# One transformer layer on one core: weights turned once, a shorter start, the last context moved into the feed stage, the last store in halves

## The chip, the cores and the metric

The kernel runs on one core of a Trainium2 chip. The metric is the time of one execution in device microseconds (us). Five engines of the core work side by side, each through its own queue in order: TensorE (PE: matmuls and transposes, with its weight loads PEld), VectorE (DVE), ScalarE (ACT), GpSimd (POOL) and SyncE (SP), which here issues all DMAs. They wait for each other by semaphores. TensorE runs at 1.2 or 2.4 GHz, as the throttle grants; a granted clock of 1.00 in a row is 2.4 GHz and 0.50 is 1.2 GHz.

## The reference

x is [2, 2048, 256] in float32: 4096 tokens of 256 features. The layer has 16 heads of 16 features and a hidden size of 768.

```
n    = layernorm(x)
q,k,v= n @ W_exp + b_exp                     # W_exp 256x768
s    = q k^T / 4, causal mask                # per batch and head, 2048x2048
x1   = x + softmax(s) v @ W_comp + b_comp
m    = layernorm(x1)
out  = x1 + (silu(m Wg^T) * (m Wu^T)) Wd^T   # Wg, Wu 768x256, Wd 256x768: int32 / 127
```

## The kernel before

**Splits.** TensorE multiplies in a reduced format (fp32r). To keep float32 precision each operand is split in two, a rounded high part and a low part (the value less its high part), and each product is three matmuls: high by high, low by high, high by low. The names end in `_hi` and `_lo`.

**Project** (`project`, L236 to L608) goes over 8 chunks of 512 tokens. A chunk is loaded (`xt`), normalised per token (`xn`), turned by TensorE's transposes so that features lie on partitions (`xT_hi`, `xT_lo`), and multiplied with W_exp: four groups of 128 rows of q and k (`project_qk`), two halves of v (`project_v`). The results go to DRAM (`qk_scratch`, `v_scratch`) and come back as operands of a unit, which is one batch and four heads (`load_unit`). The order of all engines is one list, `SLOTS_OF`: eight slots per chunk, qk 0, qk 1, v 0, qk 2, turn 0, qk 3, turn 1, v 1, where turn is a transpose of the next chunk's x. TensorE does the slot's work, ScalarE takes the high part out of PSUM (or copies v), VectorE takes the low part.

Chunk 0 has its own start. VectorE takes its statistics (L475, L482), POOL makes the inverse deviation (`inverse_deviation`, L369 and L371, a power), VectorE normalises the four tiles of 128 tokens (L489), TensorE waits for all four and then makes eight transposes into two banks (L539). VectorE makes `w_lo` (L505) and then the two `xT_lo` (L494), and the first project_qk waits for all of them. POOL waits for the bias DMA (`b_in`) ahead of its first inverse deviation. VectorE normalises chunk 1 as well (`normalise(1)`) ahead of slot 0; later chunks are normalised by POOL.

From slot 20 on, the row maxima of the first attention unit are made in between: products into a ring of three banks (L188), reduced by VectorE (L206, L209). They need `unit0` loaded (L103).

The feed weights are prepared here too, in three rounds of two chunks (gate, up, down; `W_ROUND` slots 16, 32, 48). SyncE loads 768 KB of int32 (`load_weight`). ScalarE rounds it to a high part (L439, into `kept`) and casts it again to float32 in place (L441). POOL subtracts the one from the other (`weight_rest`, L391, 1536 columns). TensorE turns the high part in three groups of four transposes and the low part in three more (`turn_weights`, L573, slots `W_TURN` = first + 1, 2, 3, 6, 7, 8), and ScalarE copies each bank `w_ps` to its place (`weight_keep`, L448). A bank is turned when the one before is copied. Before the stage ends, TensorE runs eight filling matmuls (`BORDER_FILL`).

**Attend** (`attend`, L610 to L974) goes over 8 units, each over four chunks of 512 query tokens, with 40 steps: scores, exp on ScalarE, mask on POOL, product with v. Each chunk's context is copied (`copy_out`, L785), turned (L902), copied again (L797) and divided by the row sum on POOL (`scale_ctx`: power L733, product L737), and SyncE stores it in `ctx_scratch` (`store_ctx`, L676). In the last unit the first chunk of the feed is prepared in the same steps (`FRONT`). The stage ends with the context of the last chunk: copy, four transposes, copy, power, product, store. All engines meet at the border of a stage.

**Feed** (`feed`, L1027 to L1275) goes over 8 chunks of 512 tokens. TensorE makes six pairs of gate and up products (`gate_up`, L1247, twelve matmuls for a pair), in between turns the next chunk's context (`turn`, L1225, into two banks `turn_ps`) and projects it (L1233), turns the normalised x1, and makes the down projection (`down`, L1258). VectorE adds the residual (L1188), and one DMA of 512 KB stores a chunk (`store`, L1064). SyncE loads the context and x of chunk n + 2 ahead of the store of chunk n (`load`).

## Time and profile before

| what | us |
|---|---|
| median of 3 runs (lowest, highest) | 1177.27 (1175.45, 1180.35) |
| the profiled execution | 1174.09 |
| its span | 1172.10 |
| TensorE busy | 1116.0 (95%) |
| VectorE busy | 905.6 (77%) |
| ScalarE busy | 714.9 (61%) |
| POOL busy | 335.1 (29%) |

The profile is of one execution. Times inside it count from the start of its span. "Idle before" in a row of the order in time is how long the engine had waited ahead of this instruction, with the instruction that ended the wait behind the arrow; x4 means four instructions merged in one row. A matmul's duration holds its way through the pipeline, so the next one starts before it ends; how long matmuls take in a row is read from one start to the next. By stage, the projections end with the filling matmuls at about 136 us, the attention ends at 928.75, and the feed ends with the span.

### The profile page before, as it was taken

To read this page: it belongs to the slowest core of one execution; us is meant where nothing else is said; L and a number is where in the kernel's file an instruction comes from. 1 tells how busy PE (TensorE), PEld (TensorE's weight loads), DVE (VectorE), ACT (ScalarE), POOL (GpSimd) and SP (SyncE) were. 2 spreads that over 40 slices of the span, in tenths; PEclk is the share of its full clock that TensorE was granted. 3 is DMA by queue.
4 is the path that set the end of the run, shared out by engine and by line. 5 is a ranking of instruction groups with operands and counts; after the bars stand their busy time and mean duration, and the time that the engine had idled before them with its cause. 6 is when DMAs were issued, how large, how long until landed. Compare 5 with 4: busy or idle time off the path is not lost. (4 is left out here: it accounts for less than half of the span.)

```text
span 1172.1 us, 19801 instructions
## 1 busy us (share of the span) xinstructions
PE 1116.0 (95%) x7290; PEld 635.0 (54%) x7290; DVE 905.6 (77%) x2276; ACT 714.9 (61%) x949; POOL 335.1 (29%) x425
## 2 busy tenths in 40 slices
PE   5999999999999999999999999999999799999998
PEld 4766644444444444444444444444443388888887
DVE  5688898998899899888899989889983055555553
ACT  4544377777767777786776777678677533222332
POOL 3865242142133213214213321421433311111100
PEclk9999999999999999999999999999999899999999
DMA  5898333034005105201500510342001011111101
GB/s 187 251 283 254 127 69 69 6 61 81 7 17 104 27 2 95 47 6 38 105 7 2 109 38 1 66 76 56 7 10 42 19 44 52 54 54 48 45 18 36
DMA packets 135776, 76.80 MB, mean 66 GB/s; under 512 B 91136, under 2 KB 114688, under 8 KB 135680
## 3 DMA queue, kind: packets, MB, share of 16 engines
q1 hardware_dynamic: 135680, 75.53, 26.0%
q8 instruction: 58, 0.95, 0.3%
q14 instruction: 38, 0.31, 0.1%
HBM read 45.62 MB, written 29.36 MB: 64 GB/s over the span
## 5 line engine op out<-in xcount | busy, mean ns | idle before, releaser
L817 ACT ACTIVATE probs<-score_ps 128x1024 f32<-128x1024 f32 (+3 forms) x640 | 537.2, 894 | 173.0 <-PE score_ps L911 167.7
L209 DVE TENSOR_REDUCE part_max<-ring 128x1 f32<-128x512 f32 x768 | 484.4, 684 | 46.0 <-PE ring L188 41.0
L188 PE MATMUL ring<-qk_sb 48*128 48x512 f32 (+3 forms) x1280 | 401.2, 431 | 18.8 <-DVE part_max L209 6.4
L188 PEld LDWEIGHTS ring<-qk_sb 48*128 48x128 f32 x1280 | 193.1, 184 | 308.5 <-DVE part_max L209 153.4
L931 PE MATMUL out_ps<-probs,v_sb 128*32 128x512 f32 (+3 forms) x2560 | 303.0, 546 | 0.0
L911 PE MATMUL score_ps<-qk_sb 50*128 50x512 f32 (+3 forms) x1280 | 252.0, 392 | 4.0 <-ACT probs L817 3.4
L206 DVE CUSTOM_DVE_ANT_0 unread<-ring,mask 128x384 bf16<-128x384 f32 (+3 forms) x512 | 225.8, 486 | 37.3 <-PE ring L188 36.4
L755 POOL TENSOR_SCALAR_AFFINE_SELECT probs<-probs 128x256 f32<-128x256 f32 x256 | 102.8, 408 | 374.9 <-ACT probs L817 372.1
L911 PEld LDWEIGHTS score_ps<-qk_sb 50*128 50x128 f32 x1280 | 140.3, 186 | 50.1 <-ACT probs L817 42.5
L733 POOL TENSOR_TENSOR inv_sum<-ctx_raw,minus_one 128x16 f32<-128x16 f32 x32 | 93.0, 2906 | 175.3 <-ACT ctx_raw L797 175.3
L1122 ACT ACTIVATE silu<-g_ps 128x512 f32<-128x512 f32 x48 | 28.7, 598 | 123.7 <-PE u_ps L1247 123.7
L931 PEld LDWEIGHTS out_ps<-probs,v_sb 128*32 128x32 f32 x2560 | 50.6, 108 | 75.3 <-issue 66.4
L1175 DVE SCALAR_TENSOR_TENSOR h<-u_ps,silu 128x512 f32<-128x512 f32 x48 | 33.1, 690 | 64.9 <-ACT silu L1122 64.9
L1247 PE MATMUL g_ps<-qk_sb,gu_hi 128*128 128x512 f32 x192 | 69.0, 400 | 5.1 <-PEq L616 5.1
L1247 PE MATMUL u_ps<-qk_sb,gu_hi 128*128 128x512 f32 x192 | 67.4, 392 | 0.0
L1258 PE MATMUL y_ps<-wd_hi,h_hi 128*128 128x256 f32 x192 | 55.3, 288 | 1.4 <-DVE h_lo L1180 1.1
L1258 PE MATMUL y_ps<-wd_hi,h_lo 128*128 128x256 f32 x192 | 53.7, 280 | 0.0
L1258 PE MATMUL y_ps<-wd_lo,h_hi 128*128 128x256 f32 x192 | 53.6, 279 | 0.0
L1180 DVE TENSOR_TENSOR h_lo<-h,h_hi 128x512 fp32r<-128x512 f32 x48 | 37.6, 783 | 18.8 <-ACT h_hi L1126 18.8
L1126 ACT ACTIVATE h_hi<-h 128x512 fp32r<-128x512 f32 x48 | 30.4, 634 | 34.2 <-DVE h L1175 34.2
L426 ACT ACTIVATE qk_sb<-qk_ps,bqk 128x512 fp32r<-128x512 f32 x32 | 22.0, 686 | 41.8 <-PE qk_ps L550 41.8
L1188 DVE SCALAR_TENSOR_TENSOR res<-y_ps,kept 128x512 f32<-128x512 f32 x16 | 11.1, 692 | 42.7 <-PE y_ps L1258 42.7
(121 smaller groups left out, 1106.4 us busy)
## 6 DMA issues: line engine op xcount, KB each, us to landing
qk_sb<-qk_scratch SPq DMA_DIRECT2D x384, 64.0 KB, 2.5
qk_scratch<-qk_sb SPq DMA_DIRECT2D x32, 512.0 KB, 5.4
xt<-in_L_attn_x SPq DMA_DIRECT2D x8, 512.0 KB, 5.9
v_scratch<-v_sb SPq DMA_DIRECT2D x8, 512.0 KB, 5.3
v_sb<-v_scratch SPq DMA_DIRECT2D x32, 128.0 KB, 3.6
ctx_scratch<-ctx_out SPq DMA_DIRECT2D x32, 128.0 KB, 2.0
xr<-in_L_attn_x SPq DMA_DIRECT2D x8, 512.0 KB, 5.1
ctx_now<-ctx_scratch SPq DMA_DIRECT2D x8, 512.0 KB, 4.1
```

The costliest lines, as they stand in the source:

```text
L188: mm = pe.matmul(bank[:, e * n:(e + 1) * n], ops.q(h, ROWS, slice(q_at, q_at + P)), ops.k(h, ROWS, slice(x * CH, x * CH + n)), start=(e == ...
L206: read = dve.tensor_tensor_reduce(self.unread[:, start % RING, here], bank[:, here], self.consts.mask[:, CH - n:CH], 1.0, NEG, ALU.add, AL ...
L209: read = dve.tensor_reduce(to, bank[:, here], AX.X, ALU.max)
L733: pool.tensor_tensor(inv_sum[:], ctx_raw[:, c % 2, :, HD], minus_one[:], ALU.pow).then_inc(inv_done, 1)
L755: pool.affine_select(out=at, in_=at, compare_op=ALU.is_ge, fill=0.0, base=0, pattern=[[0, 2], [1, P]], channel_multiplier=-1).then_inc(pro ...
L817: act.activation(probs[:, n % PRING, :, lo:CH], score_ps[pair][:, :, lo:CH], ACT.Exp, scale=SCALE).then_inc(probs_done, 1)
L911: mm = pe.matmul(score_ps[pair][:, e, lo:CH], ops[b].k(2 * pair + e, ROWSM, slice(jj * P, (jj + 1) * P)), ops[b].q(2 * pair + e, ROWSM, sl ...
L931: mm = pe.matmul(out_ps[VW * h:VW * (h + 1), lo:CH], ops[b].v[:, jj, h, :], probs[:, (PAIRS * j + h // 2) % PRING, h % 2, lo:CH], start=(j ...
L1175: dve.scalar_tensor_tensor(out=h[:, m % HB, :], in0=u_ps[m % 2][:], scalar=W_SCALE, in1=silu[:, m % 2, :], op0=ALU.mult, op1=ALU.mult).the ...
L1180: dve.tensor_tensor(h_lo[:, m, :], h[:, m % HB, :], h_hi[:, m, :].bitcast(F32), ALU.subtract).then_inc(h_lo_done, 1)
L1247: mm = pe.matmul(bank[:], wx[:, which, k, m * P:(m + 1) * P], xx[:, k, :], start=(i == 0), stop=(i == 3 * KD - 1))
L1258: mm = pe.matmul(y_ps[t // 2][:, (t % 2) * D:(t % 2 + 1) * D], hx[:, m, t * P:(t + 1) * P], wx[:, m, :], start=(i == 0), stop=(i == 3 * MF ...
```

## The change

**Weights.** ScalarE casts the int32 weight once, to float32 (`weight_cast`, into `kept`). TensorE turns it once, in three groups per weight (slots first + 1, 3, 6). ScalarE takes the bank out twice: rounded into the high part's place, and, after that, as it is into one of two rooms of 512 columns (`wf_raw`, in the tile `xr` that is free in this stage). POOL subtracts the high part from it, 512 columns at a time, into the low part's place, and its order in a chunk is changed. SyncE may load the next weight once the one before is cast.

**Start.** POOL waits for the bias after the first two inverse deviations. TensorE runs six matmuls of 512 columns on constants and then turns the tiles of chunk 0 one by one, as each is normalised. The first projection takes its terms in another order and waits for each operand by itself. VectorE normalises chunk 1 after its first `qk_low`.

**Border.** The last context's transposes, copy, power, product and store are moved to the head of the feed stage's queues. The attention ends with four filling matmuls.

**End.** The last chunk is stored in two DMAs of 256 KB, each after its half of the result.

```diff
-W_TURN = tuple(first + k for first in W_ROUND for k in (1, 2, 3, 6, 7, 8))
+W_TURN = tuple(first + k for first in W_ROUND for k in (1, 3, 6))
...
-                    sp.wait_ge(wf_turned, 2 * W_BANKS * i)
+                    sp.wait_ge(wf_cast, i)
...
-            def weight_rest(i):
-                pool.wait_ge(wf_cast, i + 1)
-                pool.tensor_tensor(wf, wf, wf_hi, ALU.subtract).then_inc(wf_rest, 1)
+            def weight_rest(q):
+                pool.wait_ge(wf_copied, q + 1)
+                pool.tensor_tensor(weight_room(q, 1), wf_raw[:, q % 2], weight_room(q, 0).bitcast(F32), ALU.subtract).then_inc(wf_rest, 1)
...
-            pool.wait_ge(b_in, 32)
             for n in range(2):
                 inverse_deviation(n)
+            pool.wait_ge(b_in, 32)
             for n in range(NCH):
+                v_out(n, 0)
                 if n in (2, 4, 6):
-                    weight_rest(n // 2 - 1)
-                v_out(n, 0)
+                    weight_rest((n - 2) // 2 * W_BANKS)
                 if n + 2 < NCH:
                     inverse_deviation(n + 2)
                     normalise(n + 2)
+                if n in (2, 4, 6):
+                    weight_rest((n - 2) // 2 * W_BANKS + 1)
                 if n + 1 < NCH:
                     v_out(n, 1)
+                if n in (2, 4, 6):
+                    weight_rest((n - 2) // 2 * W_BANKS + 2)
...
-                act.activation(wf_hi.bitcast(F32R), wf_int, ACT.Copy).then_inc(wf_rounded, 1)
-                act.wait_ge(wf_rounded, i + 1)
-                act.activation(wf, wf_int, ACT.Copy).then_inc(wf_cast, 1)
+                act.activation(wf_turn, wf_int, ACT.Copy).then_inc(wf_cast, 1)
...
                 act.wait_ge(wf_turned, q + 1)
-                act.activation(to[:, r * CH:(r + 1) * CH], w_ps[:], ACT.Copy).then_inc(wf_kept, 1)
+                act.activation(weight_room(q, 0), w_ps[:], ACT.Copy).then_inc(wf_kept, 1)
+                if q >= 2:
+                    act.wait_ge(wf_rest, q - 1)
+                act.wait_ge(wf_kept, q + 1)
+                act.activation(wf_raw[:, q % 2], w_ps[:], ACT.Copy).then_inc(wf_copied, 1)
...
-            normalise(1)
             dve.wait_ge(mask_made, 1)
...
                     qk_low(n, i)
+                    if s == 0:
+                        normalise(1)
...
+            def turn_first():
+                for t in range(CT):
+                    pe.wait_ge(normed, t + 1)
+                    for k in range(KD):
+                        mm = pe.transpose((v_ps if k else t_ps)[:, t * P:(t + 1) * P], xn[:, t, k * P:(k + 1) * P], consts.ident[:])
+                        if t == CT - 1:
+                            mm.then_inc(turned, 1)
...
+            def project_first():
+                for j, (wx, xx) in enumerate(terms):
+                    if j == 0:
+                        pe.wait_ge(w_hi_done, 1)
+                        pe.wait_ge(xT_hi_done, KD)
+                    elif j == 1:
+                        pe.wait_ge(w_lo_done, 1)
+                    else:
+                        pe.wait_ge(xT_lo_done, KD)
+                    for k in range(KD):
+                        mm = pe.matmul(qk_ps[0][:], wx[:, k, 0:P], xx[:, 0, k, :], start=(j + k == 0), stop=(j + k == KD + 1))
+                mm.then_inc(qk_full, 1)
...
-            for k in range(KD):
-                turn(0, k)
-            pe.wait_ge(w_lo_done, 1)
+            pe.wait_ge(k_ones, 1)
+            for i in range(WARM_FILL):
+                pe.matmul(w_ps[:], unit0.qk[:, 1, 0, 0:P], unit0.qk[:, 1, 0, 0:CH], start=True, stop=True)
+            turn_first()
...
# attend: the queues' last entries
-            store_ctx(UG - 1, 1, QC - 1)
-            scale_ctx(2 * UG - 1, QC - 1, ring_start(2 * UG - 1) + last_events)
-            take(2 * UG - 1, ("ctx_rows", QC - 1), ring_start(2 * UG - 1) + last_events)
-            fill(2 * UG - 1, 1, ("ctx_rows", QC - 1), ring_start(2 * UG - 1) + last_events)
+            for i in range(END_FILL):
+                pe.matmul(score_ps[0][:, 0, :], gu_hi[:, 0, i % KD, 0:P], gu_hi[:, 0, i % KD, 0:CH], start=True, stop=True)
...
# feed: SyncE, POOL, ScalarE, TensorE
+            context.store(sp, ctx_scratch, UG - 1, 1, QC - 1)
+            context.scale(pool, 2 * UG - 1, QC - 1)
+            act.activation(context.raw[:, (QC - 1) % 2].rearrange("p n w -> p (n w)"), t_ps[0][:], ACT.Copy
+                           ).then_inc(context.last_copied, 1)
+            for t in range(CT):
+                mm = pe.transpose(t_ps[0][:, t * P:(t + 1) * P], context.turned_back[:, (QC - 1) % 2, t * P:(t + 1) * P], consts.ident[:])
+            mm.then_inc(context.last_full, 1)
...
-            store(NCH - 1)
+            for i in range(2):
+                sp.wait_ge(res_done, (NCH - 1) * 2 + i + 1)
+                toks = out[bass.ds((NCH - 1) * CH + i * (CH // 2), CH // 2), :]
+                sp.dma_start(toks.rearrange("(t p) d -> p t d", p=P), res[:, 2 * i:2 * i + 2, :]).then_inc(stored, 16)
```

The class `Context` holds the tiles and semaphores of the context, which `attend` had as its own, and `scale` and `store` as they were.

## Rows read from the trace of the kernel before

**Rows 1.** Busy time by stretch: length, engines' busy us (instructions), granted clock, DMA, GB/s.
```profile
45.00:134.00 89.00, 83.91 (x454) 58.77 (x453) 72.31 (x200) 40.38 (x62) 46.35 (x38) 1.00 0.77 233
339.00:342.40 3.40, 3.31 (x15) 1.32 (x17) 2.00 (x7) 1.28 (x3) 0.83 (x2) 0.50 0.02 5
929.00:933.00 4.00, 3.80 (x9) 3.06 (x10) 0.00 (x0) 1.28 (x1) 2.36 (x1) 0.51 0.17 37
```

**Rows 2.** Order in time, the start: start, duration, engine, line, instruction, idle before.
```profile
7.20 0.36 DVE L482 BATCH_NORM_AGGREGATE meanvar<-stats 128x2 f32<-128x6 f32 x4
8.59 0.23 POOL L369 TENSOR_SCALAR var_eps<-meanvar 128x4 f32<-128x4 f32 x1 [4.15 <-DMA bv<-in_L_attn_b_exp]
11.28 1.75 DVE L505 TENSOR_TENSOR w_lo<-w,w_hi 128x1536 fp32r<-128x1536 f32 x1
14.12 0.69 DVE L494 TENSOR_TENSOR xT_lo<-v_ps,xT_hi 128x512 fp32r<-128x512 f32 x1
17.87 1.38 DVE L489 TENSOR_SCALAR xn<-xt,meanvar,rstd 128x256 f32<-128x256 f32 x4 [1.48 <-POOL rstd L371]
24.41 0.66 PE L539 MATMUL xT_ps<-ident,xn 128*128 128x128 f32 x4 [0.32 <-DVE xT_lo L494]
```

**Rows 3.** Order in time, a turned group of weights and the subtraction.
```profile
42.36 3.48 POOL L391 TENSOR_TENSOR w<-w,kept 128x1536 f32<-128x1536 f32 x1
42.98 0.66 PE L573 MATMUL w_ps<-ident,kept 128*128 128x128 f32 x4 [0.52 <-ACT gu_hi L448]
43.39 0.48 PE L550 MATMUL qk_ps<-xT_hi,w_hi 128*128 128x512 f32 x1
```

**Rows 4.** Two loads (issue, DMAs to landing) and the instructions that need them.
```profile
L103 SPq DMA_DIRECT2D qk_sb<-qk_scratch x1: 423/423/423, 41.8 to 41.8; - x1
DMA to landing us min/median/max: 3.6/3.6/3.6
45.83 0.33 PE L188 MATMUL ring<-qk_sb 48*128 48x128 f32 x2
62.55 1.30 SPq L329 DMA_DIRECT2D w<-in_L_ffn_w_up  x1
w<-in_L_ffn_w_up SPq DMA_DIRECT2D x1, 768.0 KB, 8.1
70.97 1.48 ACT L439 ACTIVATE kept<-w 128x1536 fp32r<-128x1536 int32 x1
```

**Rows 5.** Order in time, attention to feed; last three lines from the chain of waits.
```profile
905.31 23.44 SPq L676 DMA_DIRECT2D ctx_scratch<-ctx_out  x2
922.68 0.60 ACT L785 ACTIVATE ctxT<-out_ps 128x512 f32<-128x512 f32 x1 [1.10 <-PE out_ps L931]
924.77 2.90 POOL L733 TENSOR_TENSOR inv_sum<-ctx_raw,minus_one 128x16 f32<-128x16 f32 x1 [2.63 <-ACT ctx_raw L797]
929.20 2.90 PE g_ps L1247 x6
932.10 1.85 PE u_ps L1247 x6
934.82 1.40 PE g_ps L1247 x6
```

**Rows 6.** The last store, and DMA issues: queue, count, KB each, us to landing.
```profile
1168.77 0.37 SPq L1064 DMA_DIRECT2D out_x<-res  x1
out_x<-res SPq DMA_DIRECT2D x1, 512.0 KB, 3.0
ctx_scratch<-ctx_out SPq DMA_DIRECT2D x32, 128.0 KB, 2.0
```

**Rows 7.** Order in time, ScalarE: last chunk's context copy of three units in a row.
```profile
239.38 0.61 ACT L785 ACTIVATE ctxT<-out_ps 128x512 f32<-128x512 f32 x1
337.58 0.60 ACT L785 ACTIVATE ctxT<-out_ps 128x512 f32<-128x512 f32 x1
437.28 0.60 ACT L785 ACTIVATE ctxT<-out_ps 128x512 f32<-128x512 f32 x1
```

111 lines of the change are left out of this document (64 added, 47 removed).

## The prediction, made before the changed kernel ran

> **What bounds the kernel now.** I read the busy shares by stretch first, then the order of instructions in the three places that the diff touches, then who each waits for. The projection stage (about 15 to 134 us) is TensorE's: in 45 to 134 it is busy 83.91 of 89 us, VectorE 72.31, POOL 46.35, and the DMA engines have a share of 0.77 [rows 1]. So a transpose taken out there is time won, unless something that comes from another queue then arrives late. Ahead of it nothing is full: it is one chain from the first x tile over VectorE, POOL and ScalarE into the first projections [rows 2]. The attention stage (137 to 922 us) is touched by nothing in the diff but the places of some tiles. Its one loose term is TensorE's clock: in 339.00 to 342.40 the grant is 0.50, so 1.2 instead of 2.4 GHz [rows 1], and the unit that holds this stretch takes 437.28 - 337.58 = 99.70 us where the one ahead takes 337.58 - 239.38 = 98.20 [rows 7]. One such stretch costs 1.5 us. The feed stage is a chain of matmuls that waits for nobody: whatever makes it start earlier makes the kernel end earlier. It starts late and cold: TensorE's last product is done at 922.68, the next useful one is at 929.20, and in 929 to 933 the grant is 0.51 [rows 1, 5].
>
> **The start.** POOL's first var_eps waits 4.15 us for the bias DMA, to 8.59, while the statistics were done at 7.20 + 0.36 = 7.56 [rows 2]. With the bias wait moved behind it, it starts at about 7.6, and all behind it 1.0 earlier: w_lo starts at 10.3 instead of 11.28. It takes 1.75, and then two xT_lo of 0.69 follow. Before, there is a hole of 0.38 ahead of them (11.28 + 1.75 = 13.03 to 13.43), made by the eight transposes that all waited for the last x tile. Now six of the eight lie under the normalising of the tiles and the hole goes. The second xT_lo ends at 10.3 + 1.75 + 1.38 = 13.43 instead of 14.81 [rows 2], 1.4 earlier. Then VectorE sets the pace: statistics, POOL's power, normalise(1). Before, these 1.38 us start at 17.87; now at 17.87 - 1.4 = 16.5. The first qk_low (0.75) now goes into the wait ahead of them. Behind them stand qk_low 0.75, statistics 1.40, qk_low 0.75, xT_lo 0.69. Nothing of that has to wait any more, since the projections are then over 2 us ahead. Sum 16.5 + 1.38 + 0.75 + 1.40 + 0.75 + 0.69 = 21.5, and TensorE's second transpose of chunk 1, which waits for that xT_lo at 24.41 [rows 2], comes 2.9 us earlier. Bounds: 1.0 (POOL's wait alone) and 3.9 (one more, if VectorE's queue took a gap less than I count). The six warming matmuls run on an engine that idles until the first x tile, and cost nothing; whether they warm it hardly matters, as VectorE is the later one at 21.5.
>
> **The weights.** Before, 18 groups of four transposes; now 9. One group takes 43.39 - 42.98 = 0.41 us from its start to the next group's, at most its 0.66 [rows 3]; I take 0.45. At 42.98 a group waited 0.52 for a copy that stood behind the second cast on ScalarE [rows 3]; both cast and group are gone. Together 9 x 0.45 + 0.5 = 4.5 us off TensorE. Ends: 3.7, and 9 x 0.66 + 0.5 = 6.4. ScalarE loses three casts and keeps 18 copies, so it does less. POOL's subtraction of 1536 columns takes 3.48 [rows 3]; a third of it is 1.2, nine make 10.4, as before. The trace has no such subtraction of 512 columns: below 1.2 I see no reason, above it could be the whole 3.48. I take 1.2, as POOL has half of the stage free [rows 1]. The new wait: ScalarE may not copy bank q before POOL is through with bank q - 2. Behind it in ScalarE's queue stand the v and qk copies, and for those TensorE waits. The nearest is the third bank of a round: it is turned five slots behind the first, a slot being at least a six of matmuls of 1.40 [rows 5], so 7 us later, and the first's subtraction takes 1.2.
>
> **What arrives late then.** This is where I chose. SyncE's queue carries the stores and loads of all of that, and the loads of unit 0 follow on chunk 0's stores, so they gain the 2.9 of the start, not what TensorE gains later. (a) The last load of unit 0's first columns is issued at 41.8 and lands after 3.6, at 45.4; TensorE's first ring product follows at 45.83 [rows 4]. Now TensorE would be there at 45.83 - 2.9 - 0.45 - 0.5 = 42.0, the load at 42.5: 0.5 lost, 3.4 ahead. (b) Two groups gone in the rest of the round: 4.3 ahead. The second weight is issued at 62.55 and lands after 8.1, at 70.65; its cast starts at 70.97, so it was only 0.3 in hand [rows 4]. Now the cast could start at 66.7 and the data is there at 67.75: 1.0 lost, 3.3 ahead. The third weight, the same pattern at 105 us, has more in hand. (c) Six groups go after that, 6 x 0.45 = 2.7. TensorE ends the projections 3.3 + 2.7 = 6.0 us earlier. Bounds: 2.9 (all that TensorE gains is handed to the loads) and 2.9 + 6.4 = 9.3.
>
> **The border to the feed.** Off the path go the last context's transpose, its copy, POOL's power of 2.90 that starts at 924.77, the product, and SyncE's issue that ends at 905.31 + 23.44 = 928.75; TensorE starts 0.45 behind that [rows 5]. Now the block ends with ScalarE's copy (922.68 + 0.60 = 923.28) or the four filling matmuls, of some 0.23 us each: to 923.6. With 0.5 for the border the feed starts at 924.1. Its first four transposes take 0.5, so the gate products start at 924.6. Warm, twelve of them take twice 1.40 (a warm six of the next group), 2.8, to 927.4; before, they ended at 932.10 + 1.85 = 933.95 [rows 5]. Gain 6.6. Bounds: cold, 1.0 for the transposes and 2.90 + 1.85 for the products, to 929.8, gain 4.1; and 7.1 if the border costs nothing. The moved context has room: ScalarE's copy at 925, power and product to 929, then POOL's bias addition to about 932; VectorE wants it behind three gate pairs of 2.8 and the output projection, past 933. SyncE's store of it stands ahead of the load of chunk 2, whose data is not wanted for one chunk.
>
> A row and a rule differ here. The row: in the feed's first 4 us, after an idle stretch, the grant is 0.51 [rows 1], and after the change that idle stretch is under 1 us, behind four filling matmuls. The Trainium skill, "TensorE: Matmul & The Clock Gate", section "Part 4: PE-mode transpose", says that transposes do not count as busy time for the clock as other matmuls do. By that, four fillers and then a border with transposes would be one long pause, the products would run at 1.2 GHz, and the sum would have 4.1 in this place instead of 6.6. No row before shows transposes alone ahead of a rise or a fall.
>
> **The end.** The last store of 512 KB is issued at 1168.77 and lands after 3.0 [rows 6]. In halves, the first is issued after the first result and is done before the second. The second carries 256 KB; 128 KB of context land after 2.0 [rows 6], so a third of the way from there to 3.0 is 2.3, gain 0.7. Bounds: 0 and 1.0.
>
> **The sum.** 6.0 + 6.6 + 0.7 = 13.3 us. The profiled execution took 1174.09 (span 1172.10), so it would take 1160.8. The runs shown have a median of 1177.27, 3.2 above it: as much as two more half-clock stretches in the attention. I expect the changed kernel's runs to have as many, so 1177.27 - 13.3 = 1164.0 us.
>
> **Rivals.** *The loads pace the projections.* For it: 0.4 and 0.3 us in hand in (a) and (b). Against it: later weights and columns have more. Then only 2.9 stands there, sum 10.2, 1167.1 us. *The feed starts cold.* For it: the rule above, and the row of 929 to 933. Against it: a gap of under 1 us instead of 5. Sum 10.8, 1166.5 us. *Nothing is late.* Then 2.9 + 4.5 = 7.4 in the projections, sum 14.7, 1162.6 us. *The change doesn't thin out the work*: a subtraction of 512 columns costs POOL all of 3.48, the third bank of each round holds ScalarE and through it TensorE by about 3 us; 13.3 - 9 = 4.3, 1173.0 us. *Slower, by the clock in the attention.* Its grant falls in four such stretches now, at 339, 537, 735 and 892 (the first has its row [rows 1]). TensorE idles a little in every step there, and which of the 32 chunk starts falls cold hangs on when it comes. Each costs 1.5. With 16 more, +24.0, the time is 1188.0; from nine more on it eats the gain. Against it: the unit from 239.38 has the same work as the next and none [rows 7].
>
> **How the numbers follow.** Forecast 0.50, loads pace 0.17, cold feed 0.12, nothing late 0.09, POOL's cost 0.07, slower by the clock 0.05. What a measurement can tell from no change is 0.5%, 5.9 us. The first four are faster by more: 0.88. POOL's cost is within it: 0.07, slower 0.05. The range from 1158.0 to 1170.5 holds the first four with their bounds and one or two half-clock stretches more or less (1.5 each); it leaves out the last two and some of the edges.
>
> **What would show it.** Start: var_eps at 7.6, TensorE's second transpose of chunk 1 near 21.5. Weights: nine groups of transposes, nine subtractions near 1.2, attention starting near 130.5 instead of 136.5, a wait of about 0.5 ahead of the first ring product, and ScalarE's second cast waiting for its DMA. Border: feed 1.5 us behind the last product, grant 1.00 in its first 4 us, six gate products in 1.4. Units of 98.2 or 99.7 us in the attention. End: last issue to span's end 2.7 instead of 3.4. The prediction is wrong if attention units take another time than these two, if ScalarE waits for POOL's subtraction, or if the feed, once it has started, gives back what the border gained.

## The result, and the profile after

| what | before, us | after, us |
|---|---|---|
| median of 20 runs each (lowest, highest) | 1177.79 (1174.03, 1183.79) | 1171.80 (1163.58, 1186.04) |
| the profiled execution | 1174.09 | 1174.62 |
| its span | 1172.10 | 1172.60 |
| mean granted clock of its span | 0.991 | 0.982 |

The ratio is 0.994, with a 95% interval from 0.9919 to 0.996. That is 6.0 us by the medians, where 13.3 were forecast: faster, but by less than half, and 1171.8 lies above the range (1158.0 to 1170.5). The ratios here leave out runs that are over 1.5% above the fastest of their kernel. The profiled execution of after is no faster at all. Two more profiles of the same kernel were therefore taken, and they are read beside it.

One line sums up the attention in each of them: all 32 context copies of ScalarE, with their shortest, median and longest duration in ns and the start of the first and of the last. This is the view of one tile, of before:

```profile
L785 ACT ACTIVATE ctxT<-out_ps x32: 597/606/610, 151.3 to 922.7; 128x512 f32<-128x512 f32 x32
```

of after:

```profile
L804 ACT ACTIVATE ctxT<-out_ps x32: 597/605/607, 150.6 to 930.2; 128x512 f32<-128x512 f32 x32
```

and of the second and of the third profile of after:

```profile
L804 ACT ACTIVATE ctxT<-out_ps x32: 598/605/607, 149.6 to 946.4; 128x512 f32<-128x512 f32 x32
```

```profile
L804 ACT ACTIVATE ctxT<-out_ps x32: 598/604/607, 147.9 to 919.3; 128x512 f32<-128x512 f32 x32
```

Copy to copy, the stage took 771.4 before and 779.6, 796.8 and 771.4 after, with the same instructions. So the time of after splits as follows (each from the order in time; a minus is time gained against the profile of before).

| stretch | forecast | after | second | third |
|---|---|---|---|---|
| up to the filling matmuls ahead of the attention (133.93 before) | -6.0 | -0.75 | -1.7 | -3.4 |
| first to last context copy (771.4) | 0 | +8.2 | +25.5 | 0.0 |
| last context copy to the end of the span (249.4) | -7.3 | -7.1 | -7.0 | -6.8 |
| span | -13.3 | +0.5 | +16.7 | -10.1 |

The rows add up to the last within 0.2. The feed's part came as forecast, the projections gave between an eighth and little over half of theirs, and the attention took back from nothing to 25 us.

That is against a profile of before with a clean draw of its clock. Over the 93 runs of before whose clock is on record, the mean granted clock of the span goes from 0.980 to 0.991, and only six of them reach this profile's 0.991. So a usual run of before is longer in the attention than 771.4 too, and what the attention took back in the medians is less than in these profiles.

**The border.** Busy time of after by stretch (length, then busy us and instructions of TensorE, its weight loads, VectorE, ScalarE and POOL, then granted clock, DMA share, GB/s), the last 5 us ahead of it and its first 4:

```profile
925.00:930.00 5.00, 4.75 (x51) 1.70 (x50) 0.00 (x0) 3.35 (x7) 2.80 (x7) 1.00 0.00 0
932.00:936.00 4.00, 4.00 (x24) 3.38 (x23) 0.30 (x1) 2.89 (x5) 3.04 (x2) 1.00 0.00 0
```

Order in time of after, from the last context copy on:

```profile
930.18 0.60 ACT L804 ACTIVATE ctxT<-out_ps 128x512 f32<-128x512 f32 x1 [1.10 <-PE out_ps L949]
931.54 0.63 PE L1326 MATMUL turn_ps<-ident,ctxT 128*128 128x128 f32 x4 [0.30 <-PEq L654]
932.89 2.90 POOL L1023 TENSOR_TENSOR inv_sum<-ctx_raw,minus_one 128x16 f32<-128x16 f32 x1 [3.25 <-ACT ctx_raw L1186]
```

and its chain of waits (start, duration, what):

```profile
932.17 1.40 PE g_ps L1309 x6
933.57 1.38 PE u_ps L1309 x6
934.95 0.87 PE turn_ps L1287 x8
```

Before, the copy at 922.68 was followed by the end of the first gate pair at 933.95, 11.3 us later, at a clock of 0.51 [rows 1, 5]. Now it is 930.18 to 934.95, 4.8 us. That is 6.5 gained where 6.6 were forecast, with the grant at 1.00 and the six products in 1.40. POOL's power still takes its 2.90, and no chain runs through it.

**The end.** The DMA issues of after:

```profile
out_x<-res SPq DMA_DIRECT2D x2, 256.0 KB, 2.1
```

The halves land after 2.1 where the whole took 3.0 [rows 6]. From the end of VectorE's last result (1169.30 + 0.69 = 1169.99) to the end of the span it is 2.6 us; before, 3.4.

**The projections.** The same view as [rows 1], and a stretch in it that before did not have:

```profile
45.00:134.00 89.00, 80.68 (x416) 56.05 (x415) 72.59 (x200) 36.27 (x57) 47.23 (x42) 0.98 0.75 230
73.30:76.60 3.30, 3.30 (x16) 2.74 (x14) 1.95 (x3) 1.08 (x2) 0.00 (x0) 0.50 1.09 206
```

TensorE works 3.2 us less in these 89 us (80.68 for 83.91) and still ends only 0.75 earlier: it waits for what it did not wait for before. Order in time of after, the three waits, and ScalarE's cast that the last hangs on:

```profile
44.70 0.33 PE L188 MATMUL ring<-qk_sb 48*128 48x128 f32 x2 [0.94 <-DMA qk_sb<-qk_scratch]
59.68 0.49 PE L188 MATMUL ring<-qk_sb 48*128 48x512 f32 x2 [0.96 <-DMA qk_sb<-qk_scratch]
70.95 1.48 ACT L451 ACTIVATE kept<-w 128x1536 f32<-128x1536 int32 x1 [1.88 <-DMA w<-in_L_ffn_w_up]
72.49 0.66 PE L608 MATMUL w_ps<-ident,kept 128*128 128x128 f32 x4 [2.12 <-ACT kept L451]
```

The first and the last were in the forecast, at 0.5 and 1.0; the trace has 0.94 and 2.12, and 0.96 in the middle for the second columns of unit 0. Right behind the 2.12 the clock falls for 3.4 us. POOL's new subtraction is cheap, as forecast:

```profile
121.73 1.30 POOL L399 TENSOR_TENSOR wd_lo<-xr,wd_hi 128x512 fp32r<-128x512 f32 x1
```

**The start.** Order in time of after: POOL is first, then VectorE, then TensorE.

```profile
7.79 0.23 POOL L376 TENSOR_SCALAR var_eps<-meanvar 128x4 f32<-128x4 f32 x1 [3.35 <-DVE meanvar L494]
10.48 1.75 DVE L517 TENSOR_TENSOR w_lo<-w,w_hi 128x1536 fp32r<-128x1536 f32 x1
12.82 0.68 DVE L506 TENSOR_TENSOR xT_lo<-v_ps,xT_hi 128x512 fp32r<-128x512 f32 x1
16.48 0.75 DVE L510 SCALAR_TENSOR_TENSOR qk_sb<-qk_ps,bqk,qk_sb 128x512 fp32r<-128x512 f32 x1 [1.39 <-ACT qk_sb L438]
22.04 0.75 DVE L510 SCALAR_TENSOR_TENSOR qk_sb<-qk_ps,bqk,qk_sb 128x512 fp32r<-128x512 f32 x1 [1.02 <-ACT qk_sb L438]
17.57 0.63 PE L585 MATMUL qk_ps<-xT_lo,w_hi 128*128 128x512 f32 x1
18.00 0.41 PE L594 MATMUL v_ps<-w_hi,xT_hi 128*128 128x256 f32 x1
19.72 0.40 PE L585 MATMUL qk_ps<-xT_hi,w_hi 128*128 128x512 f32 x1
19.95 0.40 PE L585 MATMUL qk_ps<-xT_hi,w_lo 128*128 128x512 f32 x1
23.44 0.66 PE L551 MATMUL xT_ps<-ident,xn 128*128 128x128 f32 x4 [0.34 <-DVE xT_lo L506]
```

Up to the second xT_lo it went as forecast: it ends at 13.50 (forecast 13.43). Then TensorE is the slow one: VectorE waits 1.39 and 1.02 us for ScalarE's copies of its products. TensorE's matmuls of 512 columns stand 0.43 apart at 17.57 (to the next row) and 0.23 apart at 19.72. The clock rises only at 18.7, as before (18.2). The six warming matmuls did not bring it earlier in this execution, and the second transpose of chunk 1 came at 23.44, not at 21.5.

### The profile page after: what moved, and what is told of

Its sections match the earlier page's. It is cut to its first block and busy times, and to the rows that moved or that the text cites. A ratio compares the mean times of both kernels' runs of the same rounds, so it can differ in the third digit from the quotient of the medians.

```text
span 1172.6 us, 19756 instructions
## 1 busy us (share of the span) xinstructions
PE 1124.7 (96%) x7264; PEld 636.0 (54%) x7264; DVE 908.1 (77%) x2276; ACT 711.6 (61%) x946; POOL 335.8 (29%) x431
## 5 line engine op out<-in xcount | busy, mean ns | idle before, releaser
L949 PE MATMUL out_ps<-probs,v_sb 128*32 128x512 f32 (+3 forms) x2560 | 306.6, 552 | 0.0
```

Of the source, the lines that this page charges most:

```text
L949: mm = pe.matmul(out_ps[VW * h:VW * (h + 1), lo:CH], ops[b].v[:, jj, h, :], probs[:, (PAIRS * j + h // 2) % PRING, h % 2, lo:CH], start=(j ...
```

## The experiments

Every ratio is against before, on the same chip. "Fillers at" is the start of the matmuls that fill the border ahead of the attention, so the end of the projections.

### The parts alone

Border and end, start, and weights were each put alone into the kernel before:

```
border_end:   before + Context, its moved steps, END_FILL, last store in halves
start_only:   before + turn_first, project_first, b_in and normalise(1) moved, WARM_FILL
weights_only: before + weight_cast, weight_keep, weight_rest, turn_weights, W_TURN
after_again:  the changed kernel once more
```

> The kernel before with two parts of the change alone: the last context moved into the feed stage with four filling matmuls, and the last store in halves. Theory 1 (these parts keep what was forecast of them, and what is missing is missing in the projections and in the clock): 6.6 + 0.7 = 7.3 us less than before, and in the profile some 4.6 us from the last context copy to the end of the first gate pair. Theory 2 (moving these tiles and the border also changes the attention, by more half-clock stretches): the attention, from its first to its last context copy, is several us longer than the 771.4 of before, and the gain is under 4 us.

> The kernel before with the changed start alone: bias wait moved, six warming matmuls, tiles turned one by one, the first projection's terms in another order, chunk 1 normalised after the first low part. The changed kernel's trace has the second transpose of chunk 1 at 23.44 instead of 24.41. Theory 1 (TensorE's cold clock paces the start, the six warming matmuls don't raise it earlier): 1.0 us won at this place, 1.0 or less at the end of the projections, time 0 to 1 us under before. Theory 2 (the 1.0 is an accident of that execution's clock and the chain of VectorE sets the pace, as forecast): 21.5 in its profile and some 3 us won.

> The kernel before with the feed weights turned once and split by ScalarE and POOL, alone. Theory 1 (the loads on SyncE's queue pace the projections): the nine groups taken out of TensorE, 4 us, reappear as waits ahead of the first ring product and of the second weight's cast, and the filling matmuls that end the projections start at 133 to 134, as before (133.93): time within 1 us of before. Theory 2 (TensorE paces them): they start at 129.5 and the time is 4 to 4.5 us under before.

> The changed kernel once more, unchanged. Theory 1 (which half-clock stretches an execution has depends on where it happens to start against the throttle): the profile has another pattern of them than the first, which had them at 73, 152, 340, 493, 541, 695, 742 and 899 us, and the attention between the first and the last context copy another length than 779.6. Theory 2 (they belong to the kernel): the same places within a few us, and 779 to 780.

| kernel | median (lowest, highest) | ratio, 95% interval | fillers at | attention |
|---|---|---|---|---|
| border_end | 1173.45 (1168.67, 1177.91) | 0.997, 0.9946 to 0.9994 | 134.1 | 774.5 |
| start_only | 1175.93 (1172.86, 1184.96) | 0.9985, 0.9964 to 1.0007 | 133.2 | 774.4 |
| weights_only | 1177.86 (1171.03, 1194.65) | 0.9991, 0.9968 to 1.0014 | 132.9 | 793.3 |
| after_again | 1171.34 (1163.59, 1190.77) | 0.9928, 0.9903 to 0.9952 | 132.2 | 796.8 |

The profile of border_end has the forecast's head of the feed: 4.8 us from the last context copy to the end of the first gate pair, as in after. But from that copy to the end of its span it takes 243.2, so 6.2 less than before and not 7.1. The contexts of its later chunks are turned mostly 30.3 us apart, where before has 30.1. The eight profiles of kernels with this part and its four fillers, beside the three of after, all take 243.2 to 243.7 there: the feed gives back 1.1 to 1.6 of the 7.3 us that its head and its end win. Start_only has the second transpose of chunk 1 at 23.14, 1.3 earlier than before. The fillers of weights_only come 1.0 earlier, just under the 133 to 134 of theory 1, with half-clock stretches at 66 and 97 ahead of them; TensorE waits 1.4 us in all for unit 0's columns there, for which it did not wait before.

The weights part alone shows no gain that can be told from none by the ratio, and its profile has the long attention of after_again. In that one the fourth context copy of a unit and the same copy a unit later stand at 237.67 and 353.29, 115.6 apart where [rows 7] has 98.2. Busy time of after_again by stretch, in that unit and in a later one:

```profile
239.80:287.40 47.60, 47.60 (x212) 21.60 (x211) 30.32 (x65) 21.86 (x29) 11.40 (x15) 0.50 0.33 65
509.40:519.60 10.20, 10.20 (x52) 5.17 (x52) 6.86 (x20) 7.01 (x9) 0.73 (x1) 0.50 0.01 3
```

TensorE is busy all through, at half clock. Before had only stretches of 3.4 in this stage; after has 3.4 and 10.2, and border_end, without the weights part, has a 10.2 as well.

### What the clock takes, over all runs

Each run comes with the mean granted clock of its span. Through the 93 runs of before that these comparisons hold (0.980 to 0.991), the least-squares line is 1167.7 + 751 x (1 - clock) us, and single runs stand 1.0 off it. So a kernel can be set against before at equal clock. Two limits of this line have to be kept in mind. The mean counts the recorded falls alone: those of after are 41 us at half clock, and 1 - 20.5 / 1172.6 is its 0.982, with nothing for the slow matmuls ahead of 18.7. What an earlier first rise wins thus stands in the distance from the line. And beyond 0.980 to 0.991 the line is only extended: the five runs at 0.963 to 0.967 stand 1.7 to 4.6 us higher against it than the mean of the others of their kernels. The last column is the mean distance of its runs from this line, with its standard error.

| kernel | runs | median clock | distance from the line, us |
|---|---|---|---|
| before | 93 | 0.985 | 0 |
| after (20), after_again (12), after_third (6) | 38 | 0.984 | -8.8, -8.9 and -9.1 (0.4 to 0.7) |
| border_end | 12 | 0.986 | -4.2 (0.1) |
| start_only | 12 | 0.9855 | -2.5 (0.4) |
| weights_only | 12 | 0.984 | -2.4 (0.3) |

The three parts add up to 9.1, so they are additive within the errors. The start has 2.5 here, more than the 1.3 of its profile; why is open. The 20 runs that gave the result have a median clock of 0.9815, and 0.0035 x 751 = 2.6 us is what that took from them: -8.8 + 2.6 = -6.2, for the measured 6.0. The border part is worth more than its 4.2. It also took away the 6.8 us of half clock ahead of the feed, which raises the mean clock by 6.8 x 0.5 / 1172 = 0.0029, or 2.2 us on the line: 6.4 together, beside the 6.2 of its own trace. So the rest of after lost 2.6 + 2.2 = 4.8 us to the clock, against the clock of a usual run of before. This is an estimate. With means in place of medians, and all 38 runs of the changed kernel (0.9832 against 0.9861), it is 2.2 + 2.2 = 4.4, with a standard error of 0.9.

### Is it the place in time of the attention?

The border ahead of the attention was made longer, in the changed kernel and in before:

```
border14, border20 (changed kernel):   BORDER_FILL 8 -> 14, 8 -> 20
before_border12, _16, _20 (before):    BORDER_FILL 8 -> 12, 16, 20
before_again:                          before, one more profile
```

> The changed kernel with 14 instead of 8 filling matmuls at the end of the projections, so that the attention begins 1.4 us later and nothing else moves. In the profiles so far the attention took 771.4 to 774.5 us where the last projection's fillers began at 133.9 or 134.1 (before, border and end alone), and 779.6, 793.3 and 796.8 where they began at 133.2, 132.9 and 132.2. Theory 1 (how many half-clock stretches the attention has depends on when it begins against the throttle's own beat, and the change happened to move it to a worse moment): attention 771 to 775 again, runs within 10 us of each other as before, median 1168 to 1170. Theory 2 (weights turned once bring more half-clock stretches by themselves, wherever the attention begins): attention 780 to 797, median 1173.

> The same with 20 filling matmuls, so that the attention begins 2.8 us later than in the changed kernel. Theory 1 (a matter of the moment, which repeats within some us): another attention length than with 14, and not a steady fall; between 771 and 797. Theory 2 (the moment is of no account): the changed kernel's time plus 2.8, 1174.4.

> The kernel before with 12 instead of 8 filling matmuls at the end of the projections: the attention begins 0.9 us later, nothing else is changed. Theory 1 (the moment at which the attention begins decides how often TensorE's clock falls in it): another pattern of falls than 339, 537, 735, 892, attention 771 to 778. Theory 2 (long attentions come with the change): attention 771.3, time 0.9 over before.

> The kernel before with 16 filling matmuls: the attention begins 1.9 us later. By the order of the profiles so far this is the worst moment, that of the thinned-out weights alone and of the changed kernel's second profile, with 793.3 and 796.8. Theory 1: attention 788 to 797 with a long half-clock stretch near 240 us, profile over 1190. Theory 2: attention 771.3, time 1.9 over before.

> The kernel before with 20 filling matmuls: the attention begins 2.8 us later. Theory 1: past the worst moment, attention 777 to 778 as in the long-warm kernel. Theory 2: attention 771.3, time 2.8 over before.

> The kernel before once more, unchanged, for its profile alone. The ten profiles so far differ by where TensorE's clock first rose and where it fell. Theory 1 (the moment of the start against the throttle decides, in the kernel before too): another length of the attention than 771.4 us (first to last context copy), anywhere up to 797, and falls at other places than 339, 537, 735 and 892. Theory 2 (the kernel before is free of it, and only the change brings long attentions): 771 to 772 and the same four falls.

| kernel | median (lowest, highest) | ratio, 95% interval | attention | from the line |
|---|---|---|---|---|
| border14 | 1169.91 (1162.51, 1171.74) | 0.9914, 0.9892 to 0.9936 | 777.5 | -8.3 |
| border20 | 1171.60 (1170.39, 1175.60) | 0.9944, 0.9928 to 0.9959 | 774.4 | -4.9 |
| before_border12 | 1178.86 (1174.22, 1182.68) | 1.0009, 0.9988 to 1.0029 | 774.2 | +1.3 |
| before_border16 | 1182.16 (1179.22, 1185.69) | 1.0048, 1.0028 to 1.0069 | 777.5 | +2.0 |
| before_border20 | 1181.23 (1178.89, 1184.87) | 1.0043, 1.0028 to 1.0059 | 772.9 | +2.9 |
| before_again | 1173.84, one run | | 771.3 | -0.6 |

Filling matmuls alone, 0.23 us each, cost 0.9, 1.9 and 2.8 us in before, and that is what stands over the line. Eight of them cost 4.2 us by the median: the rest came by the clock. The profile of before_border16, by stretch, has the 10.2 us kind of fall that neither profile of before has:

```profile
597.10:607.20 10.10, 10.10 (x52) 4.97 (x48) 6.70 (x18) 6.85 (x9) 0.93 (x1) 0.50 0.01 2
```

So such falls are no property of the changed kernel. Before_border12 has one too, at 495, and before_again has none: its four falls begin at 339.0, 537.0, 735.0 and 892.0, where the first profile of before has them. That the delay brings them is not shown, as the three profiles with a longer border differ from before already ahead of it. In them the clock first rose at 20.2 to 20.8 (18.2 in before), it fell once at 68, and the fillers began at 135.7 to 136.3 (133.9). And the effect is small (777.5, not the 788.4 to 796.8 of the three worst profiles with the weights part), and the sign goes either way: border14 with more filling was no slower than after. The 788 to 797 that one theory wanted of before_border16 did not come.

After_third fits neither of its theories: it has before's own pattern. Its falls begin 187.8, 385.7, 583.7 and 740.7 us after its first context copy; in before it is 187.7, 385.7, 583.7 and 740.7. So the falls keep to certain places of the program, though this attention began 3.4 us earlier, and the same program can have four falls there or seven. Place in time may have a part in which of them it draws; it does not set it alone.

### Is it the pace of the projections, and the start?

```
long_warm:      WARM_FILL 6 -> 9, and in turn_first behind each tile:
+                    for i in range(1 if t < CT - 1 else 3):
+                        pe.matmul(w_ps[:], unit0.qk[:, 1, 0, 0:P], unit0.qk[:, 1, 0, 0:CH], start=True, stop=True)
weights_early:  -                if n in (3, 5):
                -                    load_weight((n - 1) // 2)
                +                if n in (2, 4):
                +                    load_weight(n // 2)
warm_ring22:    long_warm + weights_early + RING_FROM 20 -> 22
warm_noweights: long_warm without the weights part of the change
```

> The changed kernel with 9 warming matmuls instead of 6, one more behind each turned tile and three behind the last, so that TensorE hardly pauses from 5.8 us to the first projection. Theory 1 (TensorE's cold clock is why the second transpose of chunk 1 came at 23.44 and not at 21.5): the clock rises before 16 us instead of at 18.2 to 18.7, that transpose is at 21.5 to 22. Theory 2 (VectorE and POOL set it): the transpose stays within 0.3 of 23.4. At the end of the projections little of it is left in either case, as loads are waited for.

> The changed kernel with SyncE's loads of the second and third feed weight one chunk earlier in its queue. Theory 1 (ScalarE's second cast waits for its data, and the 1.7 to 2.1 us that TensorE then waits are the loss, with a half-clock stretch behind them): the wait at 72 us is gone, no half-clock stretch at 73, fillers at the end of the projections 2 to 3.5 us earlier than 132.2 to 133.2; ring products may wait 1 us more for unit 0's columns. Theory 2 (the DMA engines are full in this stage and any order only moves the wait): the wait goes over to the ring products and the fillers begin within 1 us of 132.2 to 133.2.

> The changed kernel with three edits: more warming matmuls as in the long-warm kernel, the second and third weight loaded one chunk earlier, and the first ring product two slots later (22 instead of 20), so that neither the ring nor the cast has to wait for a load. Theory 1 (loads that are waited for hold back what is left of the projections' gain): no wait of TensorE for a DMA between 38 and 90 us, the fillers at the end of the projections begin at 127 instead of 128.69 (long warm) and 133.93 (before), and with the best of the attentions 1165. Theory 2 (VectorE's reductions in the later chunks take over as the bound): they begin within 0.5 us of 128.7.

> The long-warm kernel with the weights as before the change: rounded and cast, 18 turned groups. Its fillers at the end of the projections began at 128.69. Theory 1 (the nine groups taken out of TensorE win what the loads do not take back): the fillers begin 1.5 to 4 us later, 130.2 to 132.7. Theory 2 (with loads that are waited for, the thinned-out weights win nothing): 128.7 to 129.3.

| kernel | median (lowest, highest) | ratio, 95% interval | fillers at | attention | from the line |
|---|---|---|---|---|---|
| long_warm | 1169.16 (1168.32, 1169.61) | 0.9916, 0.9903 to 0.9929 | 128.7 | 777.6 | -9.0 |
| weights_early | 1168.80 (1166.63, 1182.12) | 0.9919, 0.9902 to 0.9936 | 130.7 | 788.4 | -7.8 |
| warm_ring22 | 1168.61 (1166.11, 1179.37) | 0.9938, 0.9908 to 0.9968 | 129.7 | 774.6 | -9.1 |
| warm_noweights | 1170.22 (1168.24, 1172.45) | 0.9943, 0.9924 to 0.9962 | 132.0 | 777.4 | -6.5 |

Long_warm, order in time, the matmuls of 512 columns behind each other and the second transpose of chunk 1:

```profile
17.46 0.40 PE L587 MATMUL qk_ps<-xT_hi,w_lo 128*128 128x512 f32 x1
17.70 0.40 PE L587 MATMUL qk_ps<-xT_lo,w_hi 128*128 128x512 f32 x1
21.46 0.66 PE L551 MATMUL xT_ps<-ident,xn 128*128 128x128 f32 x4 [0.82 <-DVE xT_lo L506]
```

With nine warming matmuls and some between the tiles the clock rises at 10.2, and the transpose comes at 21.46, which is the forecast's 21.5. The start was thus right about VectorE and wrong about who was ahead of it: at half clock TensorE is the later one. VectorE no longer waits for a product there:

```profile
20.07 0.74 DVE L510 SCALAR_TENSOR_TENSOR qk_sb<-qk_ps,bqk,qk_sb 128x512 fp32r<-128x512 f32 x1
```

Border14 shows the same from the other side. It has the start of the changed kernel, its clock happened to rise at 9.2 (it fell again from 12.6 to 16.1), and its transpose came at 21.66. Over the runs the long warming cannot be told from the six matmuls of after: -9.0 from the line beside -8.8, -8.9 and -9.1. So it shows what paced this one place of the start, and not a gain in time. The same kernel (long_warm) shows what the loads take when TensorE is on time. These are its waits for them in order of time, the last through ScalarE's cast:

```profile
42.31 0.33 PE L188 MATMUL ring<-qk_sb 48*128 48x128 f32 x2 [0.51 <-DMA qk_sb<-qk_scratch]
57.11 0.50 PE L188 MATMUL ring<-qk_sb 48*128 48x512 f32 x2 [0.78 <-DMA qk_sb<-qk_scratch]
69.45 0.66 PE L610 MATMUL w_ps<-ident,kept 128*128 128x128 f32 x4 [1.50 <-ACT kept L451]
```

They are 0.51, 0.78 and 1.50, and the projections end 133.93 - 128.69 = 5.2 us earlier, near the 6.0. That is its one profile, without a half-clock stretch in this stage. Weights_early only moved a wait from the cast to the ring (order in time of weights_early):

```profile
60.21 0.50 PE L188 MATMUL ring<-qk_sb 48*128 48x512 f32 x2 [2.72 <-DMA qk_sb<-qk_scratch]
```

Warm_ring22 has no wait for a DMA between 38 and 90, and its projections still end at 129.7, 1.0 later than with the waits: VectorE took their place, and there is a half-clock stretch at 96. The view of TensorE's waits from 38 to 129 (what waited for what, us in total, times, longest) has for warm_ring22

```profile
PE xT_ps L551 <- DVE xT_lo L506: 3.7, 5, 1.2
```

and for long_warm

```profile
PE xT_ps L551 <- DVE xT_lo L506: 2.3, 4, 0.7
```

Without the weights part the end is at 132.0 instead of 128.7. Of these 3.3 the start explains 0.9 (its second transpose of chunk 1 came at 22.32), so nine groups of transposes gave 2.4 to 3.3 us net of the waits, and by the line -9.0 + 6.5 = 2.5, as in weights_only.

### Can the attention be kept warm, and what do the fillers at its end do?

```
attn_fill: long_warm + in the attention, ahead of the ring's later products of steps behind the diagonal
+            pe.matmul(bank[:], self.warm[:, 0, i % KD, 0:P], self.warm[:, 0, i % KD, 0:CH], start=True, stop=True)
end_nofill:  END_FILL 4 -> 0
warm_noend:  long_warm with END_FILL 4 -> 0
after_third: the changed kernel, on the chip of warm_noend
```

> The long-warm kernel with one more matmul of 512 columns, into a ring bank that is free, in each diagonal step but the first of the attention's third and fourth chunks: 48 in all, in the places ahead of which the clock mostly fell. Its results are not used. Theory 1 (the clock falls there because TensorE has too little to do): fewer falls, units of 98.2 to 98.5 us, attention 768 to 772, time under 1165. Theory 2 (TensorE's own work bounds these steps, or the falls come from elsewhere): each costs its 0.2 us and the falls stay: 1169 + 10 = 1179.

> The changed kernel without the four filling matmuls at the end of the attention. The Trainium skill, TensorE: Matmul & The Clock Gate, section Part 4: PE-mode transpose, says that transposes do not count as busy time for the clock; a pause then reaches from the last product to the first gate matmul, 1.9 us. Theory 1 (a pause of that length does not bring the clock down): the first six gate products take 1.4 to 1.5 us, as with the fillers, and the feed starts up to 0.9 us earlier. Theory 2 (it does): they take 2.9, as before the change.

> The long-warm kernel without the four filling matmuls at the end of the attention: the two edits that the runs so far speak for. Theory 1 (the changed kernel loses about 2 us by a cold start and 0.5 by the end fillers): median 2 to 2.5 us under the changed kernel on the same chip, fillers of the projections at 128.7, the feed's gate products 0.9 behind the last context copy's start as in the kernel without end fillers. Theory 2 (what a warm start wins is spread away by the attention's half-clock stretches): within 1 us of the changed kernel.

> The changed kernel a third time, on the chip of the warm one. Theory 1 (the start's clock and the attention's length are a matter of the moment of launch): a third pattern of falls, attention again 774 to 797 and not 771.3; median 1169 to 1172. Theory 2 (its falls are fixed): falls at the places of its first or second profile.

| kernel | median (lowest, highest) | ratio, 95% interval | attention | from the line |
|---|---|---|---|---|
| attn_fill | 1186.85 (1184.57, 1202.60) | 1.0072, 1.0059 to 1.0086 | 792.4 | +6.8 |
| end_nofill | 1168.13 (1163.33, 1187.41) | 0.9903, 0.9882 to 0.9923 | 775.8 | -8.5 |
| warm_noend | 1166.10 (1161.50, 1167.87) | 0.9889, 0.9867 to 0.9910 | 773.0 | -10.6 |
| after_third | 1169.08 (1163.98, 1173.61) | 0.9924, 0.9901 to 0.9946 | 771.4 | -9.1 |

The added matmuls make each unit at least 100.3 us long, and the falls stay; the median clock is 0.984 (0.986 without them). Busy time of attn_fill by stretch, 100 us with a fall in them:

```profile
300.00:400.00 100.00, 97.41 (x650) 43.38 (x651) 87.70 (x231) 70.50 (x91) 26.90 (x40) 0.98 0.21 44
```

TensorE has 97.41 busy of 100 there, and long_warm in the same stretch, without a fall, 97.23. Closer to a fall the profile of before says more. Here are the 5 us ahead of its fall at 339.0, and the same 5 us of the program one unit (98.2 us) earlier, behind which the clock stays at 1.00:

```profile
334.00:339.00 5.00, 4.77 (x34) 2.41 (x32) 5.00 (x13) 4.17 (x6) 1.63 (x4) 1.00 0.00 0
235.80:240.80 5.00, 4.77 (x34) 2.41 (x32) 5.00 (x13) 4.17 (x6) 1.62 (x4) 1.00 0.00 0
```

All engines did the same work, and the clock fell behind the one and not behind the other. So idle time just ahead does not decide it alone. The added matmuls cost more than they should have: 6.8 + 9.0 = 15.8 us from the line for 48 of them, where 0.2 each was expected.

End_nofill takes the four fillers away. Its chain of waits shows the feed's head no slower:

```profile
925.45 0.63 PE turn_ps L1326 x4
926.08 1.40 PE g_ps L1309 x6
```

The last context copy is at 924.54 there, so the feed starts 0.9 behind it where after takes 1.36: the fillers cost 0.45 us and keep nothing warm that would not be warm without them. Warm_noend puts that and the long warming together. It has the lowest median here, 3.0 us below the changed kernel on its chip with six runs of each and intervals that overlap, and 1.5 below it by the line (10.6 and 9.1). Its fillers ahead of the attention were to come at 128.7, as in long_warm. They came at 131.1, with half-clock stretches at 43, 64 and 95 in the projections.

### Does one part bring the deep falls?

| kernels | runs | with a mean clock of 0.976 or less |
|---|---|---|
| without the weights part: before, border_end, start_only, before_border12, 16 and 20, warm_noweights | 150 | 1 |
| with it: all the others | 97 | 13 |

The three profiles that were caught with a 47.8 us stretch (after_again, weights_only, weights_early) all have the weights part, and the stretch begins at 238 to 241 us in each, 90 us after the first context copy. Start_only, warm_noend, end_nofill and before_border20 have a fall 90 us after that copy too, of 3.4 us, the second and third of them with the weights part. So the place is weak with and without that part, and what differs is how long the clock stays down. That the weights part is the cause is not shown: 119 of the 150 runs in the first row are the kernel before with no change but its number of fillers; of those with other parts of the change 1 of 31 is so low, and weights_only, the one test of the part alone, has 2 of 12. What in that part would do it, over 110 us after its last instruction, no run here tells.

## Why the prediction was right or wrong

**The border: right at its place.** Forecast 6.6, by the trace 6.5. The 1.5 us from the last product to the feed's first transpose (1.4 by the trace), the grant of 1.00 and the six gate products in 1.4 are all there. The rival of the cold feed falls. It rested on the Trainium skill, "TensorE: Matmul & The Clock Gate", section "Part 4: PE-mode transpose", which says that transposes do not count as busy time for the clock as other matmuls do. The trace does not bear out what was drawn from it, that a pause with four transposes would leave the products at 1.2 GHz: even without any filler the first six took 1.40, not 2.90. No run has a longer pause or a longer row of transposes at this place, so the rule itself is not decided. The prediction took the rest of the feed as unchanged and named the other case as a sign of being wrong. In the three profiles of after it holds within 0.5 us; in the eight others with this part and its fillers the stretch up to the end gained 5.7 to 6.2 in place of 7.3.

**The end: right.** Forecast 0.7, by the trace 0.8; 256 KB land after 2.1, for the 2.3 taken.

**The start: wrong in mechanism.** The step that failed is "whether they warm it hardly matters, as VectorE is the later one at 21.5". VectorE is later only behind a TensorE at full clock. After rose at 18.7, chunk 0's projections ran at 0.43 us a matmul, and 1.0 us was gained at that place instead of 2.9 (1.5 and 1.3 in the second and third profile). Long_warm, which changes only the warming, comes at 21.46. In time the start did better than in these profiles: start_only stands 2.5 under the line, with a standard error of 0.4. What makes the difference is open.

**The weights: the size right, the waits behind them too small.** Nine groups less, 1.30 for POOL's subtraction (1.2 taken), and no wait of ScalarE for POOL: the rival of POOL's cost falls. Of the 4.5 us off TensorE's work, 3.2 show between 45 and 134, but of the loads' two terms (a) and (b), 0.5 and 1.0, the trace has 0.94 and 2.12, and 0.96 at a load that the sum left out. That the loads follow on the start, and so come only as early as it does, was in the forecast; with the start 1.9 late the two misses are one chain. "Fillers 6.0 earlier" became 0.75, 1.7 and 3.4 in three profiles, with a half-clock stretch at 73 in the first two; with the longer warming it was 5.2 and, with three such stretches, 2.8. The rival in which the loads pace the projections (1167.1 us) had this mechanism right in part: in warm_ring22, with no load waited for, VectorE paces them and they end no earlier.

**The attention's clock: the largest miss.** "I expect the changed kernel's runs to have as many" half-clock stretches failed, and with it the test that the text set itself: units of 98.2 or 99.7 us. After has 98.3, 99.6 and 101.6, and after_again 115.6. By the line of before the clock took some 4.8 us of the median. The sum of the misses: 13.3 - 4.8 for the clock leaves 8.5. The 2.6 that the projections lacked in the one profile of after without a half-clock stretch in that stage (6.0 - 3.4) leaves 5.9, for 6.0 measured. The line gives nearly the same without that profile: 13.3 less the 8.8 and the 2.2 that at equal clock were won is 2.3. The forecast's reading that the median of before lies above its profile by more such stretches is borne out by its clocks (0.985 and 0.991). The rival "slower, by the clock" named the place and the price of one stretch (1.5 us for 3.4 us) and had the sign of it. Its size was wrong: it wanted nine more stretches to eat the gain, and had no way to price one of 10.2 us, which costs 3.4, or of 47.8, which costs 17.4, since no row before shows one.

**What stays open.** Why the grant falls where it does in an attention whose instructions are the same, why one execution of a kernel draws 0.994 and the next 0.963, and whether it is the weights part that makes the deep falls more frequent. Two theories were tried. More TensorE work in the attention did not remove the falls. Kernels with a shifted attention had other falls, but none of the size of the worst ones.

## What to carry to other kernels

Before a gain at the front of a kernel is summed up, ask of each engine on the path at which clock it runs there: an engine that looks ahead in the sum may be the late one at half clock. When TensorE is relieved, walk through every load that was in hand by less than the relief, and let each gain only what its own queue gains. And take the profile of one execution as one draw: compare two kernels at equal granted clock over many runs, where the parts of a change add up even when the medians do not show them.

## What the runs showed of the hardware

- The same program, on the same data, took from 1163.58 to 1190.77 us, with a mean granted clock from 0.994 to 0.963; 0.01 of mean clock was worth 7.5 us in the line through the runs of before.
- Half-clock stretches came in lengths of 3.4, 6.8, 10.2 and 47.8 us within a stage in which TensorE was busy 97% of the time (748.6 of 772.0 us in before). Those of 3.4, 10.2 and 47.8 cost 1.5, 3.4 and 17.4 us, which is about a third to under a half of their length.
- They came at certain places of the program. Before, before_again and after_third have them within 0.2 us at the same four distances from the first context copy, and the 47.8 us ones begin where other kernels have 3.4. The same work of all engines over 5 us was followed by a fall once and by none one unit earlier.
- The clock's first rise varied too. It came at 18.2 in both profiles of before, with no warming matmuls, and at 18.2 to 20.8 in the other five without. With six it came at 18.7, 17.9 and 18.2 in the three profiles of the changed kernel, at 18.3 in start_only, at 16.4 to 16.9 in weights_early, end_nofill and border20, and at 9.2 in border14. With the long warming it was early each time, at 9.3 to 12.0 in five kernels.
- Ahead of the feed, end_nofill's gap of 0.97 us on TensorE with four transposes behind it left the clock at 1.00. In before, the stretch of 926.1 to 932.9, with TensorE idle for 5 us of the border, had 0.50.
